# Layer 0's edges in six groups instead of five, with tile numbers read ahead, sums in two parts, edge arrays loaded in 96 rows and layer 1's gates on VectorE

## The chip, the cores and the metric

The kernel runs on one core of a Trainium2 chip. The metric is the device time in microseconds (us), from start to end of one execution.

## The reference, cut to what matters

Four graph layers over 6250 nodes of 256 features and 100000 edges sorted by target. Each layer normalizes x, and adds its result to x. The change touches the first two.

```python
h = relu(layernorm(x))
support = h @ L0_weight                                   # layer 0
x = x + segment_sum(edge_weight[:, None] * support[dst], src) + L0_bias
h = relu(layernorm(x))
msg  = einsum('nf,rfo->rno', h, L1_weight)[type, src]     # layer 1, 16 relations
gate = sigmoid(einsum('nf,rf->rn', h, L1_gate_weight)[type, src])
x = x + relu(segment_sum(msg * edge_weight1 * gate[:, None], dst))
```

## The kernel before

Nodes lie in 49 tiles of 128 partitions. x (`t["x"]`, 49 tiles of 256) and one wide array (`t["agg"]`, 49 tiles of 272) stay in SBUF. The program is a row of stages; at the end of each, all engines meet. An order written out by hand sets each engine's queue, and semaphores join them. `freed(engine, semaphore, value)` is a wait that is left out where the value is not positive.

**setup** (L120). SP loads the five edge arrays (dst, src, type, two weights) into `s_raw`, 896 numbers to a partition: one transfer of 111 partitions (L210) and one of the rest (L211) for each. x comes in seven chunks (`load_x`, L204): the first stands behind the first edge array, the second behind all five and layer 0's weights, and behind it the four transfers that write the edges back by blocks of 128 (`edge_blk`, L218), then the other chunks, the last part of x and the bias. VectorE makes the statistics of nine tiles (L308) before it works out which tile each edge block belongs to; then it goes through the 49 tiles of layer 0's products with the other engines (L361 copies, L410 transposes, L417 products, L273 takes them to `agg`), while GpSimd adds the bias and fills the first table of sorted rows with zeros (L797).

**sorted_edges** (L800) adds layer 0's messages to x by source node. 784 blocks of 128 edges, cut where a tile ends, make 832 steps, 8 to a batch, 104 batches. A batch multiplies one-hot matrices (L1062) by rows of `agg` (`messages`, L1195); ScalarE weighs the result (`take`, L943), and GpSimd scatters it, 128 rows of 260 numbers by one indirect transfer, into a table in DRAM sorted by the source's tile (L1260). To place the rows, VectorE and TensorE count the edges of each tile beforehand: `count` (L986, L1160), `sort_here`, `rank` (L1178, L1179), `place` (L1009 to L1014). The batches are divided into groups, `GROUPS = (10, 18, 26, 26, 24)`. Each group has a table of its own, two in turn, and counts and positions of its own (`find_buckets`, `lay_out`, `compare_ends`, `set_tiles`). A group's table is read back in quads of 512 rows: `2 * GROUPS[g] + 12` of them (`quads_of`), as each tile's rows are rounded up to blocks. The quads of group g are spread evenly over the slots (four a batch) of group g+1, from its third batch on:

```python
n, lo = GROUPS[g], 4 * (first_batch(g) + 2)
for r in range(quads_of(g - 1)):
    quad_at[lo + r * 4 * (n - 2) // quads_of(g - 1)] = first_quad(g - 1) + r
```

The batches' counts for group g+1 are spread over group g in the same manner (`counts_at`). The quads of the last group come after all batches (`last_quads`). A quad takes a load by SP (`load_quad`, L905, five buffers), `localize` (L1072), a one-hot matrix by ScalarE (`select`: four L950, one L953), four products (`reduce`, L1205, each two passes, two products to one of two banks) and four adds of 256 columns to the tile of x whose number a register holds (`add`, L1085). DVE loads the quad's four tile numbers into registers (L1077) after the localize of a later quad and ahead of the first add; each add waits for the one before it, as both may go to the same tile. TensorE loads a batch's eight tile numbers (`tiles_of`, L100) at the batch's start. SP also refills the tables with zeros and copies flag rows.

**nodes(layer 1)** (L502). SP loads the weights of 16 relations into `agg`'s space and the gates' weights. VectorE makes the statistics of all 49 tiles (L687) and the scales. Then for each tile: ScalarE normalizes (L648), TensorE transposes (L755), VectorE copies (L708), TensorE multiplies by the gates' weights (L769, 16 columns, four passes) and in eight pairs of relations (L775, 512 columns, 32 passes, four banks). ScalarE makes the sigmoid (L662) and scales four pairs (L668), VectorE the other four (L717), and SP writes 2 MB to the message table (L611).

Layer 1's edges (`relation_edges`, L1266), whose adds to `agg` are already in two halves (L1338), and all later stages are left as they are.

## Time and profile before

| | us |
|---|---|
| median of three runs | 5688.58 (5678.88 to 5691.98) |
| profiled execution, its own time | 5684.57 |
| its span, first to last instruction | 5682.9 |
| TensorE, VectorE, ScalarE, GpSimd busy | 4072.8, 3944.0, 2519.4, 3309.0 |
| mean granted clock of TensorE | 0.833 of full |

PE is TensorE's matmuls, PEld its weight loads, DVE VectorE, ACT ScalarE, POOL GpSimd, SPq the DMA issues of SyncE. An instruction's row gives line, engine, operation, output<-inputs, shapes and count; in brackets, or behind the bar, the idle time of its engine just before it and what ended that. "issue" is idle time in which the engine waited for nothing that the profile shows. A matmul in float32 shows as two passes.

### The profile page before, as it was taken

To read this page: it belongs to the slowest core of one execution; us is meant where nothing else is said; L and a number is where in the kernel's file an instruction comes from. 1 tells how busy PE (TensorE), PEld (TensorE's weight loads), DVE (VectorE), ACT (ScalarE), POOL (GpSimd) and SP (SyncE) were. 2 spreads that over 40 slices of the span, in tenths; PEclk is the share of its full clock that TensorE was granted. 3 is DMA by queue.
4 is the path that set the end of the run, shared out by engine and by line. 5 is a ranking of instruction groups with operands and counts; after the bars stand their busy time and mean duration, and the time that the engine had idled before them with its cause. 6 is when DMAs were issued, how large, how long until landed. Compare 5 with 4: busy or idle time off the path is not lost. (4 is left out here: it accounts for less than half of the span.)

```text
span 5682.9 us, 77408 instructions
## 1 busy us (share of the span) xinstructions
PE 4072.8 (72%) x14423; PEld 2780.5 (49%) x14423; DVE 3944.0 (69%) x13033; ACT 2519.4 (44%) x7573; POOL 3309.0 (58%) x3523
## 2 busy tenths in 40 slices
PE   5677888897799996555655546766666577777774
PEld 3455666674444443444444434444444355555553
DVE  5566666675422224666666778888888789999998
ACT  3365667786322221000000345555554477777673
POOL 3667776770000003777777667777775477777772
PEclk9799999999999998777777778788878777777876
DMA  7899877786444444333333234444443355555553
GB/s 241 324 311 272 233 243 237 244 265 195 138 143 145 148 148 127 105 106 106 105 106 106 72 94 112 111 112 112 113 112 94 110 158 162 162 162 162 162 156 111
DMA packets 535053, 898.43 MB, mean 158 GB/s; under 512 B 73896, under 2 KB 395527, under 8 KB 529492
## 3 DMA queue, kind: packets, MB, share of 16 engines
q0 software_dynamic: 160304, 457.52, 27.4%
q1 hardware_dynamic: 374308, 436.30, 25.5%
q8 instruction: 122, 2.00, 0.1%
q14 instruction: 319, 2.61, 0.1%
HBM read 588.60 MB, written 308.81 MB: 158 GB/s over the span
## 5 line engine op out<-in xcount | busy, mean ns | idle before, releaser
L1665 POOL DMA_INDIRECT a_rows<-head_table,a_index x1664 | 1591.3, 956 | 530.4 <-issue 373.9
L1308 POOL DMA_INDIRECT e_rows<-msg_table,e_index x784 | 741.2, 945 | 1152.0 <-DMA e_index<-index_dram 913.5
L1989 PE MATMUL a_psum<-a_rows,a_S 128*128 128x272 f32 (+1 forms) x3328 | 1219.2, 527 | 69.5 <-DVE agg L1884 68.5
L1260 POOL DMA_INDIRECT sorted<-e_sent,e_index x832 | 808.6, 972 | 348.6 <-issue 193.6
L1989 PEld LDWEIGHTS a_psum<-a_rows,a_S 128*128 128x128 f32 x3328 | 824.7, 264 | 284.9 <-DVE agg L1884 114.7
L1353 PE MATMUL e_psum<-e_rows,e_S 128*128 x1664 | 586.1, 530 | 414.4 <-DVE e_S L1318 197.7
L1884 DVE TENSOR_TENSOR agg<-agg,a_psum 128x128 f32 (+2 forms) x3328 | 812.0, 284 | 76.7 <-PE a_psum L1989 59.8
L1353 PEld LDWEIGHTS e_psum<-e_rows,e_S 128*128 128x128 f32 x1664 | 450.0, 277 | 550.9 <-issue 455.5
L1085 DVE TENSOR_TENSOR x<-x,e_pred 128x256 f32 x1072 | 451.0, 421 | 348.8 <-PE e_pred L1205 195.0
L775 PE MATMUL n_pm<-agg,n_hT 128*128 128x512 f32 x1568 | 686.6, 596 | 0.0
L1205 PE MATMUL e_pred<-e_back,e_S 128*128 128x256 f32 x2144 | 564.5, 402 | 61.8 <-DVE x L1085 35.7
L1338 DVE TENSOR_TENSOR agg<-agg,e_psum 128x128 f32 x1664 | 382.2, 284 | 284.3 <-PE e_psum L1353 275.9
L1694 ACT ACTIVATE a_S<-col_no,a_stage 128x128 f32<-128x128 f32 x1664 | 508.0, 388 | 0.2
L1205 PEld LDWEIGHTS e_pred<-e_back,e_S 128*128 128x128 f32 x2144 | 410.3, 199 | 193.1 <-issue 98.9
L1195 PE MATMUL e_pmsg<-agg,e_ST 128*128 x1664 | 462.7, 414 | 39.7 <-ACT e_sent L943 39.2
L717 DVE TENSOR_TENSOR n_msg<-n_pm,n_gate 128x512 f32<-128x512 f32 x196 | 135.6, 692 | 492.2 <-PE n_pm L775 492.2
L1863 DVE TENSOR_TENSOR a_rows<-a_rows,a_bank_top 128x2048 f32<-128x2048 f32 x208 | 471.7, 2268 | 0.0
L943 ACT ACTIVATE e_sent<-e_pmsg,edges 128x256 f32<-128x256 f32 x832 | 343.0, 467 | 285.5 <-PE e_pmsg L1195 280.6
L775 PEld LDWEIGHTS n_pm<-agg,n_hT 128*128 128x128 f32 x1568 | 295.5, 191 | 351.9 <-issue 351.9
L1524 ACT ACTIVATE agg<-agg 128x1792 f32<-128x1792 f32 x6 | 10.2, 1694 | 1003.6 <-PEq L70 1003.6
L1972 PE MATMUL a_bank_join<-ident,a_join_up 1*72 1x1 f32 x208 | 35.7, 171 | 537.7 <-DVE a_join_down L1788 537.7
L1686 ACT COPY a_turned<-a_rows 128x64 f32<-128x64 f32 x208 | 62.1, 298 | 754.8 <-DMA a_rows<-head_table,a_index 754.8
(320 smaller groups left out, 5947.8 us busy)
## 6 DMA issues: line engine op xcount, KB each, us to landing
e_back<-sorted SPq DMA_DIRECT2D x268, 520.0 KB, 5.1
msg_table<-n_msg SPq DMA_DIRECT2D x49, 2048.0 KB, 7.5
a_loc_row<-loc_step SPq DMA_DIRECT2D x104, 512.0 KB
e_loc_row<-loc_half SPq DMA_DIRECT2D x104, 256.0 KB
a_rows<-head_table,a_index POOLq DMA_INDIRECT x1664
sorted<-e_back SPq DMA_DIRECT2D x24, 1040.0 KB
sorted<-zero SPq DMA_DIRECT2D x24, 1040.0 KB
sorted<-s_zeros POOLq DMA_DIRECT2D x16, 1040.0 KB
```

The source lines that it names most:

```text
L775: last = nc.tensor.matmul(pm[slot][:, :], hT[:, par, c, :], w[:, c, p * 2 * F:(p + 1) * 2 * F], start=c == 0, stop=c == 1)
L1085: nc.vector.tensor_tensor(row, row, p_red[k // 2][:, k % 2 * F:(k % 2 + 1) * F], ALU.add).then_inc(s["added"], 1)
L1195: last = nc.tensor.matmul(p_msg[i % 2][:, g % 2 * F:(g % 2 + 1) * F], ST[:, n % STR, g % 4 * P:(g % 4 + 1) * P], t["agg"][:, bass.ds(tile[ ...
L1205: last = nc.tensor.matmul(p_red[k // 2][:, k % 2 * F:(k % 2 + 1) * F], S[:, q % SR, k, :], back[:, q % BACK, k, 0:F], start=True, stop=True)
L1260: nc.gpsimd.indirect_dma_start(table(g)[:, :], bass.IndirectOffsetOnAxis(ap=index[:, b % 4, k:k + 1], axis=0), sent[:, b % 2, k, :], None) ...
L1308: nc.gpsimd.indirect_dma_start(rows[:, b % RING, :], None, t["msg_table"][:, :], bass.IndirectOffsetOnAxis(ap=index[:, b:b + 1], axis=0)). ...
L1353: last = nc.tensor.matmul(p_sum[g // 2][:, g % 2, :], S[:, b % 2, g, :], rows[:, bass.ds(slot[g], 1), :].rearrange("p a f -> p (a f)"), st ...
L1665: nc.gpsimd.indirect_dma_start(rows[:, u, g, 0:F + H], None, t["head_table"][:, :], bass.IndirectOffsetOnAxis(ap=index[:, u, g:g + 1], axi ...
L1694: last = nc.scalar.activation(S[:, u, g, :], t["col_no"][:, :], ACT.Abs, bias=stage[:, u, g, LOC:LOC + 1], scale=-1.0)
L1863: nc.vector.tensor_tensor(feats, feats, weight, ALU.mult).then_inc(s["weighed"], 1)
L1884: nc.vector.tensor_tensor(here[:, cols], here[:, cols], p_sum[g % 4][:, cols], ALU.add).then_inc(s["added"], 1)
L1989: nc.tensor.matmul(p_sum[g % 4][:, 0:WL], S[:, u, g, :], rows[:, u, g, 0:WL], start=True, stop=True).then_inc(s["sum_done"], 1)
```

## The change

Layer 0's edges go in six groups. In setup, each edge array comes as 96 rows, 15 rows and one. TensorE reads a batch's tile numbers in the second slot of the batch before; DVE reads a quad's while it is at the quad before it, where both are of one group. Each add to x becomes two of 128 columns; a half waits for all but the half just ahead of it, so the second half of a row starts without waiting for the first. Layer 1's weights (eight transfers of 512 KB) and its gates' weights (each partition gets all 4096) are loaded by SP between the loads of the last quads, after a wait for all messages. The stage of layer 1's nodes is a new function, written out without loops: statistics of ten tiles first and of the others between the tiles; six banks; ScalarE takes six pairs, VectorE two; the gates are no product of TensorE any more but, for four relations at a time, a multiply of the normalized tile with the gates' weights and a sum over 256 columns on VectorE, one tile ahead. The old function's path for layer 2, which nothing called, is gone.

```diff
-GROUPS = (10, 18, 26, 26, 24)
+GROUPS = (10, 20, 22, 21, 17, 14)
...
+EVEN = FULL // 16 * 16
...
-            sp.dma_start(raw[0:FULL, k, :], a[0:FULL * BP * P].rearrange("(p j) -> p j", p=FULL)).then_inc(loaded[k], 16)
+            for lo, hi in ((0, EVEN), (EVEN, FULL)):
+                sp.dma_start(raw[lo:hi, k, :], a[lo * BP * P:hi * BP * P].rearrange("(p j) -> p j", p=hi - lo)).then_inc(loaded[k], 16)
             sp.dma_start(raw[FULL:NBP, k, 0:REST], a[FULL * BP * P:E].unsqueeze(0)).then_inc(loaded[k], 16)
             if k == 0:
...
-            sp.wait_ge(loaded[k], 32)
+            sp.wait_ge(loaded[k], 48)
...
                 sp.dma_start(rep[:, b - first_batch(3) + 1, :, :], rep[:, 0, :, :]).then_inc(s["repeated"], 16)
-        for q in last_quads:
+        sp.wait_ge(s["msg_done"], NBAT * 4)
+        for k, q in enumerate(last_quads):
             load_quad(q)
+            if k % 4 == 0 and 1 <= k // 4 <= 9:
+                load_message_weights(sp, nc, t, ins, k // 4 - 1)
         sp.wait_ge(s["repeated"], 16 * (H - 1))
...
+        tiles_read = {}
+        def read_tiles(q):
+            if q >= NQ:
+                return
             g = quad_group[q]
             r = (q - first_quad(g)) * 4
-            _, tile = nc.values_load_multi_w_load_instructions(
+            dve.wait_ge(s["tiles_set"], 2 * g + 2)
+            _, tiles_read[q] = nc.values_load_multi_w_load_instructions(
                 tile_i[0:1, g % 2, r:r + 4], engines=(dve.engine,), min_val=0, max_val=NT - 1,
                 skip_runtime_bounds_check_because="a block's tile is cut at NT - 1 where it is written")
+        def add(q):
+            if q not in tiles_read:
+                read_tiles(q)
+            tile = tiles_read.pop(q)
+            if q + 1 < NQ and quad_group[q + 1] == quad_group[q]:
+                read_tiles(q + 1)
             for k in range(4):
                 if k % 2 == 0:
                     dve.wait_ge(s["red_done"], 2 * q + (k // 2 + 1))
                 row = t["x"][:, bass.ds(tile[k], 1), :].rearrange("p a f -> p (a f)")
-                freed(dve, s["added"], 4 * q + k)
-                nc.vector.tensor_tensor(row, row, p_red[k // 2][:, k % 2 * F:(k % 2 + 1) * F], ALU.add).then_inc(s["added"], 1)
+                for half in range(2):
+                    lo, hi = half * F // 2, (half + 1) * F // 2
+                    freed(dve, s["added"], 2 * (4 * q + k) + (half - 1))
+                    nc.vector.tensor_tensor(row[:, lo:hi], row[:, lo:hi], p_red[k // 2][:, k % 2 * F + lo:k % 2 * F + hi], ALU.add).then_inc(s["added"], 1)
...
-                    freed(pe, s["added"], 4 * q + k - 2)
+                    freed(pe, s["added"], 2 * (4 * q + k - 2))
...
+        next_tile = tiles_of(nc, pe, t, 0)
...
-            tile = tiles_of(nc, pe, t, b)
+            tile = next_tile
             rank(b + 2)
             for i in range(4):
                 messages(b, i, tile)
                 for q in due(4 * b + i, 0):
                     reduce(q)
+                if i == 1 and b + 1 < NBAT:
+                    next_tile = tiles_of(nc, pe, t, b + 1)
                 if i == 2:
...
+    t["w1_in"] = sem("w1_in")
     setup(nc, t, ins)
     sorted_edges(nc, t, ins)
-nodes(nc, t, ins, 1)
+    message_nodes(nc, t, ins)
 relation_edges(nc, t, ins)
```

The new functions, cut:

```python
def message_weights(t):
    flat_agg = t["agg"][:, :, :].rearrange("p t f -> p (t f)")
    w = flat_agg[:, 0:2 * R * F].rearrange("p (c o) -> p c o", c=2)
    gate_w = flat_agg[:, 2 * R * F:3 * R * F].rearrange("p (r f) -> p r f", f=F)
    return w, gate_w
def load_message_weights(sp, nc, t, ins, part):
    w, gate_w = message_weights(t)
    if part < 8:
        c, r = part % 2, part // 2 * 4
        sp.dma_start(w[:, c, r * F:(r + 4) * F].rearrange("p (r o) -> p r o", r=4),
                     ins["L1_gnn_weight"][r:r + 4, c * P:(c + 1) * P, :].rearrange("r p o -> p r o")).then_inc(t["w1_in"], 16)
    else:
        with nc.allow_non_contiguous_dma(reason="gate weights, one column"):
            sp.dma_start(gate_w.rearrange("p r f -> p (r f)"), ins["L1_gnn_gate_weight"].rearrange("r f a -> (r f a)").partition_broadcast(P)).then_inc(t["w1_in"], 16)
def message_nodes(nc, t, ins):
PAIRS, BANKS, QUARTER = R // 2, 6, R // 4
CHUNKS = (slice(0, 10), slice(10, NT))
MORE = 6
BY_DVE = (2, 6)
BY_ACT = tuple(p for p in range(PAIRS) if p not in BY_DVE)
    ...
    def wait_emptied(pe, m):
        if m < 0:
            return
        i, p = divmod(m, PAIRS)
        if p in BY_DVE:
            pe.wait_ge(s["by_dve"], i * len(BY_DVE) + BY_DVE.index(p) + 1)
        else:
            pe.wait_ge(s["by_act"], i * len(BY_ACT) + BY_ACT.index(p) + 1)
    ...
    def _(sp):
    for i in range(NT):
        sp.wait_ge(s["by_act"], (i + 1) * len(BY_ACT))
        sp.wait_ge(s["by_dve"], (i + 1) * len(BY_DVE))
        sp.dma_start(table_rows[i], msg[:, i % 2, :, :]).then_inc(stored[i % 2], 16)
        ...
    def _(dve):
    def gates(i, q):
        if i >= NT:
            return
        n = 4 * i + q
        if q == 0:
            dve.wait_ge(s["normed"], i + 1)
            freed(dve, s["gated"], i - 1)
        rels = slice(q * QUARTER, (q + 1) * QUARTER)
        freed(dve, s["totalled"], n - 1)
        nc.vector.tensor_tensor(part[:, n % 2, :, :], h[:, i % 3, :].unsqueeze(1).to_broadcast([P, QUARTER, F]),
                                gate_w[:, rels, :], ALU.mult).then_inc(s["multiplied"], 1)
        dve.wait_ge(s["multiplied"], n + 1)
        nc.vector.reduce_sum(total[:, i % 2, rels], part[:, n % 2, :, :], AX.X).then_inc(s["totalled"], 1)
    def copy(i):
        if i >= NT:
            return
        freed(dve, s["filled"], (i - 1) * PAIRS)
        dve.wait_ge(s["turned"], i + 1)
        nc.vector.tensor_copy(hT[:, i % 2, :, :].rearrange("p c n -> p (c n)"), pT[i % 2][:, 0:F]).then_inc(s["copied"], 1)
    def take(i, p):
        m = i * PAIRS + p
        dve.wait_ge(s["filled"], m + 1)
        dve.wait_ge(s["gated"], i + 1)
        freed(dve, stored[i % 2], 16 * (i // 2))
        nc.vector.tensor_tensor(msg[:, i % 2, 2 * p:2 * p + 2, :], pm[m % BANKS][:, :].rearrange("p (r f) -> p r f", r=2),
                                gate[:, i % 2, 2 * p:2 * p + 2].unsqueeze(2).to_broadcast([P, 2, F]), ALU.mult).then_inc(s["by_dve"], 1)
    nc.vector.memset(eps[:, :], 1e-5).then_inc(s["eps_set"], 1)
    first = CHUNKS[0].stop
    for i in range(first):
        bn(i)
    variance(0)
    scales(0)
    dve.wait_ge(t["w1_in"], 9 * 16)
    copy(0)
    for q in range(4):
        gates(0, q)
    for i in range(NT):
        gates(i + 1, 0)
        gates(i + 1, 1)
        take(i, 2)
        for k in range(first + i * MORE, min(NT, first + (i + 1) * MORE)):
            bn(k)
        if i == (NT - first + MORE - 1) // MORE:
            variance(1)
        gates(i + 1, 2)
        copy(i + 1)
        gates(i + 1, 3)
        if i == (NT - first + MORE - 1) // MORE:
            scales(1)
        take(i, 6)
    def _(act):
        ...
    def norm(i):
        if i >= NT:
            return
        act.wait_ge(s["scale_ready"], 1 if i < CHUNKS[0].stop else 2)
        freed(act, s["turned"], i - 2)
        freed(act, s["totalled"], 4 * (i - 2))
        nc.scalar.activation(h[:, i % 3, :], t["x"][:, i, :], ACT.Relu, bias=shift[:, i:i + 1], scale=rstd[:, i:i + 1]).then_inc(s["normed"], 1)
    def take(i, p):
        m = i * PAIRS + p
        act.wait_ge(s["filled"], m + 1)
        freed(act, stored[i % 2], 16 * (i // 2))
        for r in (2 * p, 2 * p + 1):
            last = nc.scalar.activation(msg[:, i % 2, r, :], pm[m % BANKS][:, r % 2 * F:(r % 2 + 1) * F], ACT.Copy,
                                        scale=gate[:, i % 2, r:r + 1])
        last.then_inc(s["by_act"], 1)
    act.wait_ge(s["eps_set"], 1)
    deviation(0)
    norm(0)
    norm(1)
    for i in range(NT):
        act.wait_ge(s["totalled"], 4 * (i + 1))
        freed(act, s["by_dve"], len(BY_DVE) * (i - 1))
        nc.scalar.activation(gate[:, i % 2, :], total[:, i % 2, :], ACT.Sigmoid).then_inc(s["gated"], 1)
        act.wait_ge(s["gated"], i + 1)
        for p in BY_ACT:
            take(i, p)
            if p == BY_ACT[1]:
                norm(i + 2)
            if p == BY_ACT[2] and i == (NT - CHUNKS[0].stop + MORE - 1) // MORE:
                deviation(1)
    def _(pe):
    def turn(i):
        if i >= NT:
            return
        pe.wait_ge(s["normed"], i + 1)
        freed(pe, s["copied"], i - 1)
        for c in range(2):
            last = nc.tensor.transpose(pT[i % 2][:, c * P:(c + 1) * P], h[:, i % 3, c * P:(c + 1) * P], t["ident"][:, :])
        last.then_inc(s["turned"], 1)
    turn(0)
    pe.wait_ge(t["w1_in"], 9 * 16)
    for i in range(NT):
        pe.wait_ge(s["copied"], i + 1)
        for p in range(PAIRS):
            m = i * PAIRS + p
            wait_emptied(pe, m - BANKS)
            for c in range(2):
                last = nc.tensor.matmul(pm[m % BANKS][:, :], hT[:, i % 2, c, :], w[:, c, p * 2 * F:(p + 1) * 2 * F], start=c == 0, stop=c == 1)
            last.then_inc(s["filled"], 1)
            if p == 4:
                turn(i + 1)
```

## Rows read from the trace of the kernel before

**Rows 1.** Busy by stage: stretch, us, PE, PEld, DVE, ACT, POOL, clock, DMA, GB/s

```profile
0.00:44.60 44.60, 2.28 (x9) 1.62 (x9) 12.96 (x39) 3.22 (x5) 2.84 (x19) 1.00 0.51 141
...
156.10:1279.70 1123.60, 920.12 (x3641) 680.60 (x3639) 713.69 (x1876) 734.33 (x1973) 799.93 (x823) 0.93 0.87 267
1279.70:1460.70 181.00, 135.67 (x480) 83.01 (x480) 107.09 (x301) 120.33 (x302) 8.64 (x9) 0.94 0.65 185
1460.70:1484.40 23.70, 1.96 (x8) 1.45 (x9) 18.97 (x60) 2.84 (x5) 0.00 (x0) 0.56 0.64 178
1484.40:2191.40 707.00, 706.60 (x1855) 328.61 (x1855) 155.51 (x243) 190.43 (x487) 0.00 (x0) 1.00 0.42 142
```

**Rows 2.** Timeline of setup: start, us, instruction, idle before it

```profile
39.29 0.75 DVE L308 BATCH_NORM_STATS2 s_stats<-x 128x6 f32<-128x256 f32 x2 [18.62 <-DMA x<-in_x]
```

**Rows 3.** Busy time and DMA in two stretches of setup

```profile
10.00:22.00 12.00, 0.63 (x2) 0.50 (x2) 4.52 (x17) 2.67 (x4) 0.00 (x0) 1.00 0.20 77
47.00:60.00 13.00, 11.48 (x64) 9.07 (x64) 9.28 (x27) 8.20 (x20) 4.76 (x6) 1.00 1.07 364
```

**Rows 4.** Costliest groups of the page: busy us, mean ns, idle before

```profile
L1260 POOL DMA_INDIRECT sorted<-e_sent,e_index x832 | 808.6, 972 | 348.6 <-issue 193.6
...
L1085 DVE TENSOR_TENSOR x<-x,e_pred 128x256 f32 x1072 | 451.0, 421 | 348.8 <-PE e_pred L1205 195.0
...
L1338 DVE TENSOR_TENSOR agg<-agg,e_psum 128x128 f32 x1664 | 382.2, 284 | 284.3 <-PE e_psum L1353 275.9
...
L717 DVE TENSOR_TENSOR n_msg<-n_pm,n_gate 128x512 f32<-128x512 f32 x196 | 135.6, 692 | 492.2 <-PE n_pm L775 492.2
```

**Rows 5.** Timeline of POOL, after the last message

```profile
1283.73 0.96 POOL L1260 DMA_INDIRECT sorted<-e_sent,e_index  x1 [0.30 <-issue]
```

**Rows 6.** Busy time in the second to fifth group of batches

```profile
252.20:458.70 206.50, 156.51 (x612) 115.13 (x612) 126.12 (x328) 121.18 (x325) 144.18 (x149) 0.93 0.99 288
458.70:737.30 278.60, 221.65 (x883) 165.23 (x883) 172.63 (x455) 177.31 (x474) 202.54 (x209) 0.93 0.86 247
737.30:1035.80 298.50, 253.54 (x1010) 189.37 (x1010) 200.54 (x533) 205.68 (x554) 202.11 (x209) 0.93 0.78 242
1035.80:1279.70 243.90, 220.93 (x939) 168.57 (x938) 168.45 (x453) 196.57 (x533) 180.30 (x187) 0.98 0.87 266
```

**Rows 7.** Timeline of PE, one batch of the fourth group

```profile
896.98 0.33 PE L1178 MATMUL e_prank<-e_past,e_ones 18*128 18x400 bf16 x1 [1.22 <-issue]
...
906.57 0.34 PE L1160 MATMUL e_ppast<-e_ahead,e_pick 128*26 128x400 bf16 x1 [2.88 <-DVE e_ahead L986]
...
911.32 0.34 PE L1178 MATMUL e_prank<-e_past,e_ones 19*128 19x400 bf16 x1
```

**Rows 8.** Timeline of the tail, its first add and one quad

```profile
1301.36 0.98 DVE L1085 TENSOR_TENSOR x<-x,e_pred 128x256 f32 x2 [0.42 <-issue]
...
1323.73 2.23 PE L1205 MATMUL e_pred<-e_back,e_S 128*128 128x256 f32 x8 [0.41 <-DVE x L1085]
...
1324.70 0.16 DVE L1072 TENSOR_TENSOR e_srcl<-e_back,e_tile_row 128x4 f32<-128x4 f32 x1
...
1325.17 0.98 DVE L1085 TENSOR_TENSOR x<-x,e_pred 128x256 f32 x2 [0.31 <-PE e_pred L1205]
...
1326.30 0.89 PE L1205 MATMUL e_pred<-e_back,e_S 128*128 128x256 f32 x3 [0.33 <-DVE x L1085]
```

**Rows 9.** Timeline of DVE in layer 1's edges

```profile
2300.92 1.85 DVE L1338 TENSOR_TENSOR agg<-agg,e_psum 128x128 f32 x8 [0.17 <-PE e_psum L1353]
```

**Rows 10.** Timeline of weight loads between two tiles of layer 1's nodes

```profile
1816.75 0.53 PEld L769 LDWEIGHTS n_pg<-n_gate_w,n_hT 128*128 128x128 f32 x4
...
1817.19 0.30 PEld L775 LDWEIGHTS n_pm<-agg,n_hT 128*128 128x128 f32 x2
```

**Rows 11.** Groups by line on DVE up to 2200 us

```profile
L687 DVE BATCH_NORM_STATS2 n_stats<-x x49 | 16.1, 406 | 0.2 <-issue 0.2
...
L394 DVE TENSOR_REDUCE s_split<-s_raw 128x7 f32<-128x896 f32 x1 | 1.1, 1085 | 0.1
```

More of the change, by code:

```diff
@@ L549, in nodes @@
-        n_weights = {1: 2, 2: 3}[layer]
-        def pipeline(eng, first, second):
-            def pair(it):
-                first(it, 1)
-                second(it, 0)
-                first(it + 1, 0)
-                second(it, 1)
-            first(0, 0)
-            pair(0)
-            with eng.Fori(1, NT // 2) as it:
-                pair(it)
-            second(NT // 2, 0)
-        def pipeline_two(eng, first, between, second):
-            def pair(it, last=False):
-                first(it + 1, 0)
-                between(it, 1)
-                second(it, 0)
-                if not last:
-                    first(it + 1, 1)
-                between(it + 1, 0)
-                second(it, 1)
-            first(0, 0)
-            first(0, 1)
-            between(0, 0)
-            pair(0)
-            with eng.Fori(1, NT // 2 - 1) as it:
-                pair(it)
-            pair(NT // 2 - 1, last=True)
-            second(NT // 2, 0)
+        rstd, shift, eps = sb("rstd", [P, NT]), sb("shift", [P, NT]), sb("eps", [P, 1])
@@ new lines, in message_nodes @@
+        h, hT = sb("h", [P, 3, F]), sb("hT", [P, 2, 2, P])
+        part, total, gate = sb("part", [P, 2, QUARTER, F]), sb("total", [P, 2, R]), sb("gate", [P, 2, R])
+        msg = sb("msg", [P, 2, R, F])
+        pT, pm = [bank(f"pT{i}") for i in range(2)], [bank(f"pm{i}") for i in range(BANKS)]
+        names = ["chain", "eps_set", "stat_done", "var_ready", "std_ready", "scale_ready", "normed", "turned", "copied", "filled",
+                 "by_act", "by_dve", "multiplied", "totalled", "gated"]
@@ L588, in _ @@
             def _(sp):
-                if layer == 1:
-                    for c in range(2):
-                        sp.dma_start(w[:, c, :].rearrange("p (r o) -> p r o", r=R),
-                                     ins[weight][:, c * P:(c + 1) * P, :].rearrange("r p o -> p r o")).then_inc(weights_in, 16)
-                    with nc.allow_non_contiguous_dma(reason="small gate weights"):
-                        for c in range(2):
-                            sp.dma_start(gate_w[:, c, :], ins["L1_gnn_gate_weight"][:, c * P:(c + 1) * P, 0].rearrange("r p -> p r")).then_inc(weights_in, 16)
-                else:
-                    sp.dma_start(w[:, :, :], ins[weight].rearrange("(c p) o -> p c o", p=P)).then_inc(weights_in, 16)
@@ L618, in _ @@
[L618 to L635 removed]
+                for i in range(NT):
+                    sp.wait_ge(s["by_act"], (i + 1) * len(BY_ACT))
+                    sp.wait_ge(s["by_dve"], (i + 1) * len(BY_DVE))
+                    sp.dma_start(table_rows[i], msg[:, i % 2, :, :]).then_inc(stored[i % 2], 16)
@@ new lines, in _ @@
+                act.wait_ge(s["eps_set"], 1)
+                deviation(0)
+                norm(0)
+                norm(1)
+                for i in range(NT):
+                    act.wait_ge(s["totalled"], 4 * (i + 1))
[8 more added lines that the diff above has]
+                            deviation(1)
```

241 lines of the change are left out of this document (53 added, 188 removed).

## The prediction, before the changed kernel ran

> **What bounds the kernel now.** I read the stage windows first, then each touched stage. Only the first 2191 us are touched [rows 1]: setup until its first product at 44.6, layer 0's messages from 156.1 to 1279.7, the reductions left over (the tail, 181.0 us), a gap of 23.7 until layer 1's first product, 707.0 us of products. The engines hand over at each stage's end, so stages add. The profiled execution took 5684.57 us, 4.0 under the median of the three runs; I sum against it.
>
> Setup: DVE waits 18.62 us for x's second chunk [rows 2]. Ahead of that chunk on SP's queue stand the edge arrays in 111 rows; meanwhile the DMA engines are 20% busy at 77 GB/s, where loads of 128 rows reach 364 GB/s [rows 3].
>
> Messages: 104 batches of 10.8 us. POOL is the floor: 832 scatters, 8 a batch, at 0.96 + 0.30 us make 10.1 a batch [rows 4, 5]. By group (the first from 156.1 to 252.2) a batch takes 9.6, 11.5, 10.7, 11.5 and 10.2 us [rows 6]. The fourth (64 quads in 24 of its 26 batches, counts besides) is slower than the fifth (64 in 22, no counts): there PE waits for DVE's count operand, 2.88 us in one case, with the messages behind it, and that batch takes 14.3, from rank to rank [rows 7].
>
> Tail: 60 quads, 2.57 us apart [rows 8]. DVE has hardly a rest: two pairs of adds of 0.98, a wait between, the localize, the read of the tile numbers. Layer 1's products: 49 tiles of 14.43 us, PE busy 706.6 of 707.0 [rows 1].
>
> **Setup, -20 us.** Before x's second chunk stand 1.9 MB of edges, 0.9 of x and 0.26 of weights: with the chunk 4.0 MB, 11 us at 364 GB/s. Issued from 3 us on, the chunk is there at 14 to 17 instead of 39; then the chain to 44.6 follows unchanged, so the first product comes near 22. What follows (edge blocks, bias, fills) hangs on the same queue and moves along. I take 20 of the 22. Bounds: 0 if 96 rows ran at 77 GB/s, 24. The five extra issues cost SP 0.3 us each, inside the wait. The Trainium skill ("DMA: Bandwidth & Descriptors", "Why a DMA increments its semaphore by 16 and not by 1") says that the largest divisor of the outer dimension up to 16 sets the number of engines: 3 for 111 rows, 16 for 96, 15 for the remaining 15. By this rule the loads leave 3 engines, and the gain is the whole 22.
>
> **Tail, -58 us.** *Halved adds*: eight half adds of layer 1's edges run from start to end in 1.85 us [rows 9]; four whole ones now take 0.98 + 0.22 + 0.98 = 2.18 [rows 8]. That is 0.33 less, of which I keep 0.2: the round of a bank (half of PE's 2.23, half of 1.85, some 0.25 for the handovers, as PE starts about 0.15 after DVE's pair) is 2.3, so 2.37 a quad. From the first add at 1301.36 to 1460.7 the 60 quads took 159.3 us, 2.65 each, 0.08 over the clean step [rows 1, 8]; I take 2.45. *Tile numbers ahead*: on DVE the read stands between the same two neighbours as before, only for the next quad, so the sequencer spends the same time there: 0, bounds 0 to -0.31 a quad, the gap between localize and add [rows 8]. On PE it moves from the batch's start to after its second slot, where the sequencer stops for it as well: 0, bounds +0.3 to -1.22 a batch, the idle ahead of one rank [rows 7]. *Groups*: the last one leaves 40 quads, not 60. 159.3 us become 40 x 2.45 = 98: -61. Eight weight loads of 0.5 MB and one of 2 MB now share the queue with 40 loads of 0.53 MB: 27 MB in 100 us are 270 GB/s, under 364, so they fit, but the 2 MB stand ahead of three quads: +3. SP's added wait (all messages done) is met before the scatters it waits for anyway.
>
> **Messages, +43 us.** 12 quads more exist (6 groups round up their blocks), and 240 of 280 fall among the batches, where 208 of 268 did. Quads a batch, outside each group's first two: 0, 1.8, 2.6, 2.95, 3.6, 3.83. Demand a batch [rows 6]: the old fifth group is busy 7.02 us on DVE and 9.21 on PE. Without its 2.67 quads (DVE 4 x 0.421 + 0.16 each, PE eight passes, about 1.9) [rows 4, 8], 2.1 and 4.1 are left; with 3.83, DVE at its 2.37 step, that makes 11.2 and 11.4. ACT grew by 1.37 from the third group to the fifth for 0.82 quads, so 8.19 + 1.16 x 1.67 = 10.1. DMA moves 3.4 MB, 9.3 us at 364 GB/s. The new last group is thus past POOL's floor on two engines: 11.9 with a little friction. The fifth has 0.23 quads less, but counts besides: 12.6. The fourth, DVE 9.7 with its counts, is loaded like the old fourth: 11.5. The third 10.8, like the old third; the second 11.1, a little under now, as it has 12 refills and not 16. Each later group's first two batches go at 10.2. Sum 96 + 222 + 238 + 239 + 209 + 163 = 1167 against 1123.6. Bounds: POOL's floor all along, 1065 to 1085; or the 14.3 of [rows 7] in every batch with three quads and more, 1273. I take the engines' sums because the old fifth group, with 2.91 quads in most batches DVE-loaded at 2.1 + 2.91 x 2.57 = 9.6, ran at 10.2. The sixth layout of lanes is in the friction.
>
> **Layer 1's nodes, -29 us.** *Start*: now 1.6 us of handover, 49 statistics in 16.1 [rows 11], then the chain to the first product at 23.7 [rows 1]. With 10 statistics (3.3) and weights in place: 1.6 + 3.3 + 4.5 (of the 6.0 of small steps, without the gates' product) = 9.4: -14.3. Bounds: 0 were the weights late, -16. *Gates leave PE*: four passes of 0.11, 0.44 us a tile [rows 10], x 49 = -21.6. *Gates on DVE*: four times a multiply and a sum over 1024 columns. A sum over 896 takes 1.09 [rows 11], so 1.22, and I take the multiply as the same (at most 1.38, twice a take from PSUM [rows 4]): 9.8 a tile; with two takes of 0.69 and a copy like an add's 0.42, 11.6 of the 14.0 that PE needs, hidden; with six statistics of 0.33 in the first seven tiles 13.6, barely. What is not hidden is the start: DVE does tile 0's gates (9.8) and half of tile 1's before it copies tile 1's operand; PE, with 14 us of tile 0, waits about 5.4. +1 for the second chunk's variance, +1 for the slow first passes. ACT takes six pairs instead of four; it is busy 190 of 707 us now, and half as much again would leave it free for most of a tile [rows 1]. Sum 9.4 + 5.4 + 49 x 13.97 + 2 = 701.3 against 730.7.
>
> **Sum.** 5684.6 - 20 + 43 - 58 - 29 = 5621 us.
>
> **A rule against the halves.** The trace's row is 0.22 us from half to half [rows 9]. The Trainium skill ("VectorE: DVE Perf Modes", "The TRN2 errata") says that each instruction pays a fixed latency, small tiles pay it per tile, and advises 512 elements and more. By that rule halving costs time; it is the second rival.
>
> **Rivals.**
> 1. *The groups hurt (slower).* Every batch with three quads or more, 46 of them, blocks PE at the count or at the banks. It decides from 1.4 us a batch above my 11.5 to 12.6 (46 x 1.4 = 64). At 14.3 it is 46 x 2.3 = 106: 5727. For: such batches exist in the old fourth group. Against: the old fifth, as dense in quads, does not show them. 4%.
> 2. *Halves save nothing.* If the next half waited for the whole 0.284 [rows 4] of the one ahead, eight would take 2.27, not 1.85, and a quad 2.6 with what stands between: tail +7, messages +35: 5663. Against: [rows 9]. 9%.
> 3. *Messages stay on POOL's floor.* The relief of DVE ends the blocking, 1085 to 1120 us in place of 1167: about 5560. For: the old fifth group at 10.2; an early read of the tile numbers would help here as well. 22%.
> 4. *DVE bounds layer 1's tiles.* With waits between multiply and sum a tile takes 14.6: +30, 5651. 8%.
> 5. *96 rows change nothing*, the late chunk having another cause: 5641. 4%.
> My forecast, within 25 us, has the remaining 53%.
>
> **How the numbers follow.** A measurement can tell some 0.2% (11 us) here. Forecast, 3, 5 and most of 2 and 4 are faster: 0.93. Same: the upper ends of 2 and 4, 0.03. Slower: rival 1, 0.04. The range leaves out rival 1 and the far end of 3: 5560 to 5668; unknown costs (messages -60 to +60 round their term, setup -4 to +20) are in it.
>
> **What would show it.** First product near 22 us and no wait of DVE for x over 5 us; in the tail 2.4 to 2.5 us from quad to quad, 40 of them, and no quad load landing over 12 us late; message batches by group as listed, PE waiting for the count no longer than now; the gap before layer 1's products under 11 us, one wait of PE of about 5 us at its second tile, then 13.97 us a tile with PE over 98% busy. I am wrong if batches of the last two groups take over 13.5, or under 10.5, or if a tile of layer 1 takes over 14.2.

## The result, and the profile after

The changed kernel takes 5629.83 us (median of 4 runs, 5620.8 to 5632.89); before took 5683.73 us beside it on the same chip (4 runs). The ratio is 0.9903, with a 95% interval of 0.9892 to 0.9915. The forecast was 5621. The profiled execution took 5632.89 us, with a span of 5630.9 us.

First the stages, each from its hand-over to the next one, as in [rows 1]: stretch, us, PE, PEld, DVE, ACT, POOL, clock, DMA share, GB/s. The fourth line is the gap ahead of layer 1's products.

```profile
0.00:25.90 25.90, 2.34 (x10) 1.68 (x10) 13.04 (x39) 3.27 (x5) 2.84 (x19) 1.00 0.87 243
138.60:1308.00 1169.40, 964.19 (x3901) 716.18 (x3899) 822.97 (x3029) 793.03 (x2133) 803.25 (x830) 0.93 0.85 264
1308.00:1436.20 128.20, 84.98 (x320) 58.73 (x320) 78.53 (x362) 80.35 (x202) 2.84 (x3) 0.91 0.72 220
1436.20:1444.70 8.50, 0.73 (x3) 0.36 (x3) 5.16 (x21) 2.36 (x4) 0.00 (x0) 0.75 0.00 0
1444.70:2135.70 691.00, 688.69 (x1664) 307.57 (x1664) 561.45 (x584) 276.65 (x686) 0.00 (x0) 0.99 0.44 146
```

| stage | before | after | difference | forecast |
|---|---|---|---|---|
| setup to its first product | 44.6 | 25.9 | -18.7 | -20 |
| layer 0's messages | 1123.6 | 1169.4 | +45.8 | +43 |
| tail of reductions | 181.0 | 128.2 | -52.8 | -58 |
| gap and layer 1's products | 730.7 | 699.5 | -31.2 | -29 |

The rest of setup's loop (111.5 and 112.7) and all behind 2191 us (3491.5 and 3495.2) moved by 1 and 4 us. The messages of one and the same schedule also scatter: 1157.3 to 1169.4, 1163.0 in the mean, in the five profiled executions in which they should be alike (the changed kernel and those of experiments 3 to 6), so a difference of up to 12 us there means nothing. The changed kernel's is the longest of the five; by their mean the messages grew by 39 us and not by 46.

*Setup.* VectorE's wait for x's second chunk is 3.54 us, where [rows 2] have 18.62; in the stretch from 10 to 22 us the DMA engines move 285 GB/s, where [rows 3] have 77.

```profile
10.00:22.00 12.00, 0.63 (x2) 0.50 (x2) 5.95 (x22) 2.67 (x4) 0.00 (x0) 1.00 1.08 285
...
20.50 0.76 DVE L310 BATCH_NORM_STATS2 s_stats<-x 128x6 f32<-128x256 f32 x2 [3.54 <-DMA x<-in_x]
```

*Messages.* The second to the sixth group of batches, against [rows 6]:

```profile
235.90:447.50 211.60, 163.26 (x643) 118.53 (x643) 134.42 (x463) 126.60 (x342) 148.36 (x154) 0.92 0.94 274
447.50:695.10 247.60, 203.31 (x839) 153.83 (x839) 175.66 (x655) 170.35 (x461) 180.10 (x187) 0.93 0.79 241
695.10:934.80 239.70, 206.62 (x849) 157.25 (x848) 179.23 (x680) 174.24 (x469) 163.90 (x169) 0.93 0.83 257
934.80:1143.20 208.40, 179.63 (x758) 135.79 (x757) 164.64 (x635) 156.57 (x423) 132.37 (x139) 0.96 0.81 249
1143.20:1308.00 164.80, 142.73 (x615) 108.95 (x613) 122.09 (x488) 131.99 (x353) 106.83 (x112) 0.99 0.85 257
```

A batch takes 10.6, 11.3, 11.4, 12.3 and 11.8 us (97.3 for the first group's ten): each within 0.55 us of the forecast. The forecast's demands, 11.2 us for VectorE and 11.4 for TensorE, are those of a batch with 3.83 quads. All 46 quads that the last group reads back fall in the last 12 of its 14 batches, so these are the ones to look at:

```profile
1156.80:1308.00 151.20, 134.15 (x579) 103.01 (x577) 116.31 (x472) 121.45 (x326) 96.28 (x102) 0.99 0.86 259
```

One of them takes 12.6 us (forecast 11.9). TensorE is busy for 11.2 of it and ScalarE for 10.1, as forecast, but VectorE for 9.7 and not 11.2. The group's first two batches take 6.8 us each, and not 10.2, which hides the difference in the mean of 14. What stands beside the work shows in VectorE's waits from 1143.2 to 1308 (us in total, times, longest):

```profile
DVE e_srcl L1022 <- DMA e_back<-sorted: 22.4, 19, 3.8
DVE x L1051 <- PE e_pred L1171: 8.0, 11, 2.1
```

L1022 is the localize. It waits for a quad's load, and the adds that TensorE needs done are queued behind it.

*Tail.* 40 quads from a first add at 1322.7, 2.84 us each; 13 of the 39 steps are the clean one of 2.31 us. Most of the others hold a wait for a load: 16 such waits, 14.2 us in all. The longest is behind the 2 MB of gate weights (L521), as DVE and SP, then PE have it:

```profile
1409.67 0.51 SPq L521 DMA_DIRECT2D agg<-in_L_gnn_gate_weight  x1
...
1419.85 0.16 DVE L1022 TENSOR_TENSOR e_srcl<-e_back,e_tile_row 128x4 f32<-128x4 f32 x1 [4.04 <-DMA e_back<-sorted]
1420.43 1.84 DVE L1051 TENSOR_TENSOR x<-x,e_pred 128x128 f32 x8 [0.42 <-issue]
```

```profile
1415.03 1.97 PE L1171 MATMUL e_pred<-e_back,e_S 128*128 128x256 f32 x8 [1.16 <-DVE x L1051]
1421.49 6.32 PE L1171 MATMUL e_pred<-e_back,e_S 128*128 128x256 f32 x16 [4.49 <-DVE x L1051]
```

Eight half adds run in 1.84 us, as in [rows 9]. The 16 passes after the idle time take 6.32 us, where eight before it took 1.97: the idle costs a second time, by the clock (0.52 of full from 1421 to 1427 us, in the last section's lines).

*Layer 1.* Of TensorE's two waits from 1444 us to the end of the products (3.0 us together), one of 0.68 stands ahead of the first product and one at the second tile:

```profile
1464.15 10.55 PE L722 MATMUL n_pm<-agg,n_hT 128*128 128x512 f32 x20 [2.30 <-DVE n_hT L628]
```

It is busy 688.69 of 691.00 us. The second tile starts 19.50 us after the first, the third 15.75 after the second; later tiles are 13.95 us apart.

### The profile page after: what moved, and what is told of

The parts are those of the page before. It is cut to its first block and busy times, and to the rows that moved or that the text cites. A ratio compares the mean times of both kernels' runs of the same rounds, so it can differ in the third digit from the quotient of the medians.

```text
span 5630.9 us, 79757 instructions
## 1 busy us (share of the span) xinstructions
PE 4036.0 (72%) x14327; PEld 2758.5 (49%) x14327; DVE 4417.1 (78%) x14545; ACT 2624.3 (47%) x7832; POOL 3305.5 (59%) x3523
## 5 line engine op out<-in xcount | busy, mean ns | idle before, releaser
L1051 DVE TENSOR_TENSOR x<-x,e_pred 128x128 f32 x2240 | 513.7, 283 | 204.1 <-PE e_pred L1171 173.7
L1171 PEld LDWEIGHTS e_pred<-e_back,e_S 128*128 128x128 f32 x2240 | 429.2, 199 | 196.6 <-issue 126.1
L1493 ACT ACTIVATE agg<-agg 128x1792 f32<-128x1792 f32 x6 | 10.2, 1693 | 1004.4 <-PEq L70 1004.4
L683 ACT ACTIVATE n_msg<-n_pm,n_gate 128x256 f32<-128x256 f32 x588 | 246.2, 470 | 401.5 <-PE n_pm L722 363.5
```

The source lines that it names most:

```text
L1051: nc.vector.tensor_tensor(row[:, lo:hi], row[:, lo:hi], p_red[k // 2][:, k % 2 * F + lo:k % 2 * F + hi], ALU.add).then_inc(s["added"], 1)
L1171: last = nc.tensor.matmul(p_red[k // 2][:, k % 2 * F:(k % 2 + 1) * F], S[:, q % SR, k, :], back[:, q % BACK, k, 0:F], start=True, stop=True)
```

## Experiments

All ratios are to the kernel before, run beside each kernel on the same chip, with 95% intervals; the changed kernel's is 0.9903 (0.9892 to 0.9915). 0.0010 is 5.7 us. The kernels of experiments 1 to 4 ran on one chip, those of 5 to 8 on a second, those of 9 to 12 on a third; there the kernel before took 5678.1, 5664.4 and 5667.3 us, and beside the changed kernel 5683.7. So one and the same kernel differs by up to 19 us between these groups, and the closest comparison is within a group. In the kernels below, only what the diff or the line above it shows differs.

**1. The old groups in the changed kernel.**

```
-GROUPS = (10, 20, 22, 21, 17, 14)
+GROUPS = (10, 18, 26, 26, 24)
```

> The changed kernel with layer 0's edges in the five groups of before (10, 18, 26, 26, 24 batches); everything else as changed. It prices the new groups alone. My theory (groups cost in the messages, because there are 60 more quads and one group more in the loop with less work per quad, and pay in the tail): the messages stage falls from 1169 to about 1100 to 1125, the tail grows from 40 to 60 quads at the step of 2.31 to 2.84 us that the changed kernel's tail shows, so by 46 to 57 us, to about 180; the sum is 5620 to 5640, within 10 us of the changed kernel. Rival (the groups are what pays): the messages hardly change (1155 or more), and the run is slower by 30 us or more. Rival (the groups only hurt): faster by 15 us or more.

Ratio 0.9892 (0.9874 to 0.9911). The two stretches, messages and tail:

```profile
137.00:1232.50 1095.50, 896.52 (x3641) 668.54 (x3640) 748.05 (x2708) 732.17 (x1973) 797.66 (x823) 0.94 0.87 274
1232.50:1422.40 189.90, 128.47 (x481) 88.81 (x480) 117.50 (x542) 120.36 (x302) 8.64 (x9) 0.90 0.69 209
```

Together 1285.4 us, where the changed kernel takes 1297.6 and that of experiment 3, on this chip, 1290.6. The groups move time from the tail into the messages, and nothing is gained by it. The tail is longer than I expected (180). What I called 60 more quads are 32 more among the batches (240 for 208).

**2. Whole adds in the changed kernel** (and the counts of the waits on the adds halved, on VectorE and TensorE).

```
-for half in range(2):
-    lo, hi = half * F // 2, (half + 1) * F // 2
-    freed(dve, s["added"], 2 * (4 * q + k) + (half - 1))
-    nc.vector.tensor_tensor(row[:, lo:hi], ...)
+freed(dve, s["added"], 4 * q + k)
+nc.vector.tensor_tensor(row, row, ...)
```

> The changed kernel with each partial sum of layer 0 added in one instruction of 256 columns, as before, in place of two of 128. My theory (one half runs beside the other's write-back, which takes a quad's clean step from 2.45 to 2.31 us, and lets VectorE keep up in the dense groups): the tail's clean step returns to 2.45 to 2.5, the tail grows by 6 to 10 us, the messages grow by 10 to 35 us since VectorE's adds stand at 1.85 per quad in place of what the halves take; the whole is slower by 15 to 45 us. Rival 2 of the prediction (halves save nothing): the same time within 8 us, with the tail's step at 2.31 still.

Ratio 0.9977 (0.9966 to 0.9988). The messages take 1212.2 us, 42.8 more; the tail 127.3, 0.9 less, where I had expected 6 to 10 more. Its clean step is back at 2.50, and yet the tail is no longer, since its other steps are set by loads. The halves pay 42 us, nearly all of it among the messages.

```profile
137.30:1349.50 1212.20, 998.12 (x3901) 722.19 (x3899) 780.62 (x2068) 794.98 (x2134) 802.52 (x830) 0.92 0.82 255
1349.50:1476.80 127.30, 92.43 (x320) 57.16 (x320) 72.22 (x201) 80.36 (x202) 2.75 (x3) 0.93 0.72 222
```

A clean quad of this tail, as DVE and PE have it:

```profile
1392.12 2.23 PE L1168 MATMUL e_pred<-e_back,e_S 128*128 128x256 f32 x8 [0.93 <-DVE x L1048]
1392.19 0.98 DVE L1048 TENSOR_TENSOR x<-x,e_pred 128x256 f32 x2 [0.21 <-DVE x L1048]
1393.09 0.15 DVE L1022 TENSOR_TENSOR e_srcl<-e_back,e_tile_row 128x4 f32<-128x4 f32 x1
1393.49 0.98 DVE L1048 TENSOR_TENSOR x<-x,e_pred 128x256 f32 x2 [0.25 <-PE e_pred L1168]
1394.62 2.23 PE L1168 MATMUL e_pred<-e_back,e_S 128*128 128x256 f32 x8 [0.27 <-DVE x L1048]
```

**3. VectorE reads the tile numbers at the quad itself** (the call of read_tiles a quad ahead is taken out).

```
-if q + 1 < NQ and quad_group[q + 1] == quad_group[q]:
-    read_tiles(q + 1)
```

> The changed kernel, but VectorE reads a quad's tile numbers at the quad itself and not a quad ahead. My theory (the reading costs nothing that another engine's work doesn't hide in the messages, and in the tail the loads of a register stand on the same sequencer either way): the same time within 10 us, the clean step of the tail 2.3 to 2.4. Rival (reading ahead is what took the step from 2.49 to 2.31, and the halves did nothing): the step returns to 2.45 to 2.6, the tail grows by 6 to 12 us, the messages by 15 us or more.

Ratio 0.9900 (0.9885 to 0.9916), messages 1164.8, tail 125.8, clean step 2.31. The reading ahead is worth nothing that can be told.

**4. The edge arrays in 111 rows and 1** (and the waits for them at 32 in place of 48).

```
-for lo, hi in ((0, EVEN), (EVEN, FULL)):
+for lo, hi in ((0, FULL),):
```

> The changed kernel with the edge arrays loaded in 111 rows and 1, as before, in place of 96, 15 and 1. My theory (the 111 rows go by few DMA engines and hold up the second chunk of x behind them): the second chunk lands near 38 us again, the first product comes near 44 in place of 25.9, and the whole is 17 to 20 us slower; no stage after the setup changes. Rival 5 of the prediction (the rows change nothing, the first product came early by something else): within 5 us of the changed kernel, and the second chunk lands near 20.

Ratio 0.9940 (0.9926 to 0.9954), 21 us more. The second chunk's wait and the first 44.5 us are those of before again:

```profile
10.00:22.00 12.00, 0.64 (x2) 0.50 (x2) 4.51 (x17) 2.67 (x4) 0.00 (x0) 1.00 0.20 78
0.00:44.50 44.50, 2.29 (x9) 1.62 (x9) 12.97 (x39) 3.23 (x5) 2.84 (x19) 1.00 0.50 141
```

```profile
39.17 0.75 DVE L310 BATCH_NORM_STATS2 s_stats<-x 128x6 f32<-128x256 f32 x2 [18.49 <-DMA x<-in_x]
```

**5. TensorE reads the tile numbers at the batch's start** (both early reads are taken out).

```
-tile = next_tile
+tile = tiles_of(nc, pe, t, b)
...
-if i == 1 and b + 1 < NBAT:
-    next_tile = tiles_of(nc, pe, t, b + 1)
```

> The changed kernel, but TensorE reads a batch's tile numbers at the batch's start, as before, and not in the batch ahead. My theory (its sequencer stops for the read in either place, and behind the read stands other waiting anyway): the same time within 12 us, a batch of the last group still 11.5 to 12.1 us. Rival 3 of the prediction (an early read is what relieves TensorE): 1.22 us a batch come back, some 60 us or more of messages, at least 0.3 us a batch, 30 us.

Ratio 0.9919 (0.9906 to 0.9933), messages 1162.0, the last group 11.84 us a batch. The intervals of the two kernels overlap, and the trace shows no stage that grew. Nothing either way that these runs can tell.

**6. Layer 1's weights at the start of its stage.**

```
 for k, q in enumerate(last_quads):
     load_quad(q)
-    if k % 4 == 0 and 1 <= k // 4 <= 9:
-        load_message_weights(sp, nc, t, ins, k // 4 - 1)
...
+for part in range(9):
+    load_message_weights(sp, nc, t, ins, part)
 for i in range(NT):
     sp.wait_ge(s["by_act"], (i + 1) * len(BY_ACT))
```

> The changed kernel, but layer 1's weights (eight loads of 0.5 MB and the gates' 2 MB) are issued at the start of layer 1's node stage, not among the quad loads of the tail. My theory (the tail's extra 21 us over 40 clean steps of 2.31 are mostly these loads): the tail falls from 128 to 112 to 120, the gap of 8.5 grows to 20 to 30, the sum is slower by 5 to 15 us. Rival (the excess has another cause, the quads' own loads): the tail stays at 125 to 128, and the sum is slower by 12 to 20 us. If the tail fell and the gap stayed below 16, loading early would be worth nothing.

Ratio 0.9919 (0.9905 to 0.9933). Tail, then gap:

```profile
1294.50:1409.20 114.70, 80.50 (x320) 55.40 (x320) 78.33 (x362) 80.30 (x202) 2.83 (x3) 0.96 0.68 192
1409.20:1430.20 21.00, 0.72 (x3) 0.36 (x3) 5.14 (x20) 2.68 (x4) 0.00 (x0) 0.55 0.88 300
```

The tail falls by 13.5 us and the gap grows by 12.5. Loading early takes the gap away and gives it back in the tail: 1 us in all by the profile. The ratio is 9 us higher than the changed kernel's, with an interval that overlaps it, and the same as experiment 5's on this chip.

**7. The localize later.** One slot later among the messages, and behind the quad's adds in the tail.

```
-for q in due(4 * b + i, 3):
+for q in due(4 * b + i, 2):
     localize(q)
...
-    if q + 3 < NQ:
-        localize(q + 3)
     add(q)
+    if q + 3 < NQ:
+        localize(q + 3)
```

> The changed kernel, but VectorE subtracts a quad's tile (the localize, which waits for the quad's load) one slot later among the messages, two slots ahead of its adds and not three, and in the tail behind the adds of the quad and not ahead of them. In the changed kernel's trace VectorE waits 17.0 us in the fifth group, 22.4 in the sixth and 14.2 in the tail for a load at this instruction, with adds behind it that TensorE waits for. My theory (the dense groups are held up by this order, in addition to the engines' own sums): these waits fall to under 15 us together, the fifth and sixth group and the tail lose 10 to 35 us together. Rival (TensorE and VectorE bound the dense groups by their work alone, so a wait for a load only takes the place of a wait for TensorE): the same time within 8 us. It may also move the wait to ScalarE's select and TensorE behind it, slower by up to 15 us.

Ratio 0.9858 (0.9843 to 0.9873), 26 us under the changed kernel, and 34 to 37 us under the kernels of experiments 5 and 6, which ran on this chip (medians 5583.9 against 5620.6 and 5617.6). The last two groups, then the whole tail, then VectorE's waits in the last group:

```profile
926.40:1125.50 199.10, 177.55 (x757) 135.37 (x757) 163.22 (x635) 157.53 (x424) 132.91 (x138) 0.97 0.83 261
1125.50:1276.60 151.10, 139.65 (x616) 109.63 (x616) 120.83 (x488) 131.50 (x355) 107.68 (x111) 1.00 0.88 281
```

```profile
1276.60:1388.30 111.70, 82.46 (x321) 57.12 (x320) 77.03 (x362) 80.58 (x202) 2.88 (x3) 0.92 0.82 253
```

```profile
DVE x L1051 <- PE e_pred L1171: 15.1, 25, 2.1
DVE e_srcl L1022 <- DMA e_back<-sorted: 5.1, 3, 2.4
```

The waits for loads in the last group fall from 22.4 to 5.1 us, and its batch from 11.8 to 10.8 us; the fifth group's batch falls from 12.3 to 11.7, the tail by 16.5 us though it still carries the weights. VectorE does the same work: only its order was in the way. The last group's 12 batches with quads:

```profile
1137.40:1276.60 139.20, 130.68 (x579) 103.52 (x578) 114.78 (x472) 122.73 (x331) 98.94 (x102) 1.00 0.90 286
```

One takes 11.6 us where it took 12.6, and TensorE is busy for 10.9 of it.

**8. Loads five slots ahead.**

```
-for q in due(4 * b + i, 4):
+for q in due(4 * b + i, 5):
     load_quad(q)
```

> The changed kernel, but a quad's load is issued five slots ahead of its adds and not four (there are five buffers), so that it has a slot of some 3 us more to land. My theory (late loads hold VectorE up, as in the run with the later localize): VectorE's waits for loads in the fifth and sixth group fall from 39 us to under 20, and the messages lose 5 to 25 us; the tail, where the buffers set the lead, stays. Rival (the buffer comes free no earlier, so the load isn't either, and SyncE's queue with the next batch's row stands behind it): the messages stay within 6 us, or grow by up to 15.

Ratio 0.9939 (0.9926 to 0.9953), 20 us slower than the changed kernel by the ratios, and 10 us slower than experiment 5 on this chip. The profile agrees with the latter: messages 1174.8 and tail 124.4 us, where experiment 5 has 1162.0 and 127.3: the rival held. VectorE's waits in the last two groups and the drain of this kernel, from 936 to 1312, and then those of the changed kernel from 934.8 to 1308:

```profile
DVE e_srcl L1022 <- DMA e_back<-sorted: 30.6, 30, 6.0
...
DVE e_ST L1012 <- DMA e_loc_row<-loc_half: 10.0, 17, 1.0
```

```profile
DVE e_srcl L1022 <- DMA e_back<-sorted: 39.4, 36, 5.2
```

What the quads' loads gain, the next batch's row loses, which is queued on SyncE behind them: 40.6 against 39.4.

**9. The kernel before with the new groups alone.**

```
-GROUPS = (10, 18, 26, 26, 24)
+GROUPS = (10, 20, 22, 21, 17, 14)
```

> The kernel before with the new groups (10, 20, 22, 21, 17, 14) and nothing else of the change. My theory (with whole adds VectorE can't keep up in the dense groups, as in the run of the changed kernel with whole adds, so the groups alone cost more in the messages than the tail's 20 quads give back): messages 1200 to 1220 in place of 1123.6, tail 118 to 130 in place of 181, slower than before by 20 to 45 us. Rival (the prediction's own terms for the groups, -41 of the tail's 20 quads at 2.65 less and +43 for the messages, hardly lean on the halves): within 10 us of before.

Ratio 1.0093 (1.0078 to 1.0108): slower.

```profile
157.10:1359.20 1202.10, 984.62 (x3901) 720.03 (x3900) 781.04 (x2068) 793.52 (x2133) 803.71 (x830) 0.93 0.82 257
1359.20:1479.00 119.80, 90.47 (x321) 55.34 (x320) 71.62 (x201) 80.46 (x202) 2.80 (x3) 0.96 0.66 183
```

Against [rows 1], the messages grow by 78.5 and the tail falls by 61.2, so 17 us are lost; by the ratio it is 53. Two things make up the difference of 36. [rows 1] are of an execution of 5684.57 us, and beside this experiment the kernel before took 5667.3, 17 us less. And the profiled execution (5699.85) is the lowest of four; the others lie 19 to 25 us above it. So the ratio has the size, 53 us, more than the 20 to 45 I expected.

**10. The kernel before with the halves alone** (and the counts of the waits on the adds doubled, on VectorE and TensorE).

```
-freed(dve, s["added"], 4 * q + k)
-nc.vector.tensor_tensor(row, row, ...)
+for half in range(2):
+    lo, hi = half * F // 2, (half + 1) * F // 2
+    freed(dve, s["added"], 2 * (4 * q + k) + (half - 1))
+    nc.vector.tensor_tensor(row[:, lo:hi], ...)
```

> The kernel before with each partial sum added in two halves and nothing else of the change. My theory: messages 1095 to 1105 in place of 1123.6 (the changed kernel with the old groups took 1095.5), tail 170 to 173 in place of 181 (60 quads at 2.31 for 2.49), 30 to 40 us faster. Rival (the prediction's sizing: 2.37 for 2.49 in the tail and nothing in messages on POOL's floor): 7 to 15 us faster. Rival 2 (halves save nothing): the same time.

Ratio 0.9962 (0.9949 to 0.9976): 22 us faster by the ratio, less than my 30 to 40 and more than the rival's 15. Against [rows 1], with the same 17 us between them, the profile has 37.2 in the messages:

```profile
154.50:1240.90 1086.40, 895.33 (x3641) 666.05 (x3639) 749.02 (x2709) 731.22 (x1973) 799.05 (x823) 0.94 0.88 276
1240.90:1415.50 174.60, 121.10 (x480) 82.86 (x480) 117.28 (x542) 120.36 (x302) 9.14 (x10) 0.94 0.68 192
```

The clean step of the tail is 2.31, and the tail gives 6.4 us. So the messages give most of it even with the old groups.

**11. The later localize, and the weights in twelve loads of 0.5 MB**, one behind every third quad (the gates' 2 MB in four parts; VectorE and TensorE wait for all twelve).

```
-if k % 4 == 0 and 1 <= k // 4 <= 9:
-    load_message_weights(sp, nc, t, ins, k // 4 - 1)
+if k % 3 == 1 and k // 3 < 12:
+    load_message_weights(sp, nc, t, ins, k // 3)
```

> The changed kernel with the later localize, and with layer 1's weights in twelve loads of 0.5 MB behind every third quad of the tail, in place of eight of 0.5 and one of 2 MB behind every fourth. With the later localize alone two steps of the tail stood out, 4.59 and 3.60 us, just behind the 2 MB. Theory: they fall to under 3.2, the tail from 111.7 to 106 to 110, the whole 2 to 6 us under the run with the later localize (ratio to before 0.984 to 0.986). Rival (the queue's bytes are the same, so the delay is only spread): the tail stays at 110 to 113.

Ratio 0.9852 (0.9837 to 0.9867). The tail is 111.8 us. The steps of 4.59 and 3.60 are gone, but two of 3.03 and 3.18 are new, and the first add comes 1.2 us later after the messages' end: my expectation missed, the rival's held.

**12. The same with the old groups.**

> As the run before it, with the old groups (10, 18, 26, 26, 24). Theory (the old groups gain less from the later localize in the messages, but as their tail has 60 quads they gain more there: some 60 x 0.3): messages 1083 to 1095, tail 145 to 160, the sum 10 to 20 us under the same kernel with the new groups. Rival (the dense groups lost only by the early localize, so now the new groups pay): slower than it by 2 to 10 us.

Ratio 0.9847 (0.9834 to 0.9860), the lowest of all, with an interval that overlaps the two before it. Messages 1084.8 and tail 163.6, 1248.4 together, against 1139.6 and 111.8, 1251.4, with the new groups. I had expected 10 to 20 us; it is none that can be told. The tail's 60 quads now take 2.36 each, but the first add comes 22.1 us after the last message (14.8 with the new groups), as its last scatter is issued 10.2 us after that message, and not 2.7.

## Why the prediction was right, and where its reasons were not

The sum held because each of its four terms came within 6 us, the messages and the tail by errors that cancelled. What stands behind them:

**Setup, right.** 18.7 of 20, and experiment 4 turns it back in full. Rival 5 is out. By the Trainium skill ("DMA: Bandwidth & Descriptors", "Why a DMA increments its semaphore by 16 and not by 1") 111 rows use 3 of the engines and 96 rows 16; the traces agree: in experiment 4 the 16 engines are busy for a share of 0.20, the time of 3.2 engines, at 78 GB/s, and after the change for all of it, at 285.

**Halves, right.** The clean step falls from 2.50 (experiment 2) to 2.31: 0.19 us, where I kept 0.2 of 0.33; my 2.37 started from a step of 2.57, a little above the clean one. Rival 2 is out by experiments 2 and 10. It priced its loss at 7 us in the tail and 35 in the messages; 42.8 were in the messages, and none in the tail, where loads and not adds made the other steps long. Two halves of 0.283 are busy for 0.57 us where a whole add takes 0.42, but ahead of a whole add VectorE stands idle for the one before it, 0.14 us within a pair (0.98 for two of 0.42) and 0.21 between pairs. The rule of the Trainium skill ("VectorE: DVE Perf Modes", "The TRN2 errata"), that small instructions pay a fixed latency each, agrees with the busy time; the time of the kernel goes the other way.

**Messages, the right number by a wrong step, and by luck.** The step that failed is the demand of the last group on VectorE, "DVE at its 2.37 step, that makes 11.2". The 2.37 is a step with its waits in it, and I counted it as work: in the batches with 3.83 quads VectorE is busy 9.7 us. The demands on TensorE and ScalarE held (11.2 for 11.4, 10.1 for 10.1). These batches took 12.6 us all the same, and not 11.9, because VectorE stood at the localize for a load, 22.4 us in the group, with the adds behind it and TensorE behind these. Experiment 7 shows it: with that wait moved they take 11.6, 0.7 over TensorE's busy time. "Each later group's first two batches go at 10.2" failed as well: from the second group to the sixth they took 12.8, 15.0, 9.6, 8.9 and 6.8 us each. Their sum is 106 us for my 102, so the misses cancelled. The third group's 10 us over the forecast lie in its first two batches, and the second group's 10 us under it in the others (10.3 for 11.1).

Rival 3 is out for this kernel: even in experiment 7 the messages take 1139.1 us, above its 1120. But its reason, that relief of VectorE ends the blocking, holds for the old groups, where the halves brought the messages from 1123.6 to 1086.4 us (experiment 10). Its other reason, the early read, is out (experiments 3 and 5, each alone).

**Tail, near by two errors.** The term "+3" for the weight loads was mis-sized: experiment 6 measures 13.5 us (12.6 against the tail of experiment 5, on the same chip). The 40 quads without the weights are near my 98 us: 100.2 in experiment 6, as their clean step is 0.06 lower than I took and the others are longer. What made up for the weights is the first add, 14.7 us after the last message and not 21.7 as before, which I had left as it was. It is the groups' doing: with the new groups alone it comes at 14.8 (experiment 9), with the old ones at 22.1 (experiment 12). The 27 MB in 100 us were under the 364 GB/s, as I had reckoned; what I left out is that VectorE waits in order, so a load that is late by a little stops adds whose data is there. Experiment 7 shows that too: with the localize behind the adds the tail falls to 111.7 us with the weights in it.

**Layer 1, right.** The gap is 8.5 (9.4), a tile 13.95 (13.97). Rival 4 is out: TensorE idles 2.3 us in 691. The wait at the second tile is 2.30 us and not 5.4, but the slow passes behind the two idle times cost 5 us (19.50 and 15.75 for two tiles of 13.95, less the wait) and not 1, and the sum of the stage came out 1.8 us lower. (14.43 less 0.44 is 13.99, not the 13.97 of the sum; that is 1 us.) That the gap's -15.2 is a gain of the whole is not so: experiment 6 shows that the early loads cost the tail as much as they save here. The stage's real gain is in the products, 707.0 and 691.0 us, where TensorE has 191 recorded passes fewer (1855 and 1664). No run takes out the gates' move alone: that it is the cause rests on TensorE being busy 706.6 of the 707.0 us before, and on the 0.44 us a tile of [rows 10].

**The groups.** I had them as the source of a gain in the tail that the messages nearly eat up. With halves they give nothing that can be told (experiments 1 and 12); with whole adds they cost 53 us (experiment 9). So part of what the halves gave in this change, they gave by making good the groups: 42 us with the new groups, 22 with the old.

## What to carry to other kernels

Don't add up steps as demand: a step taken from a stage where an engine waits holds its waits, so take busy time for the load and name the waits one by one. Hold a demand against the batches that it was reckoned for: over the whole last group TensorE is busy 10.2 us a batch and seems 1.2 under its demand, over the 12 batches with quads it is 0.2. On an engine that works in order, an instruction that waits for a transfer belongs behind all work whose data is there (moving one such wait, in the messages and in the tail, gave 26 to 37 us here). And when a stage shrinks because its loads were moved ahead, look for their cost in the stage that now holds them. Last, compare a time or a profile with one taken beside it: here one and the same kernel differed by up to 19 us between groups of runs, as much as several of these changes are worth.

## What the runs showed of the chip

Four whole adds of 128x256 on VectorE, each waiting for the one before it, stand 0.14, 0.21 and 0.14 us apart, idle, in the clean quads of experiment 2; eight of 128x128, each waiting for the one before the last, run in 1.84 us without idle time, 0.22 us from start to start at 0.283 each (the 1.56 us ahead of the last one's start, by seven).

After 4.49 us of idle TensorE ran at a granted clock of 0.52 for the next 6 us, near its lower level of 1.2 GHz, and then at 1.00 again. After the 2.30 us of idle at layer 1's second tile the clock was 0.72 over 6 us, and then 1.00. The first of these stretches, the one behind it, and the second:

```profile
1421.00:1427.00 6.00, 5.51 (x14) 4.35 (x14) 3.23 (x16) 3.64 (x10) 0.00 (x0) 0.52 0.13 43
1427.00:1436.00 9.00, 6.71 (x28) 4.44 (x26) 7.16 (x32) 1.41 (x4) 0.00 (x0) 1.00 0.01 3
...
1464.00:1470.00 6.00, 5.85 (x10) 2.58 (x11) 5.93 (x7) 1.47 (x5) 0.00 (x0) 0.72 0.31 108
```

So one wait of 4 us in the tail cost 4 and then some 2 more: the next two quads' first adds come 3.25 and 3.41 us after the one ahead (1420.43, 1423.68, 1427.09), where a clean step is 2.31.
